# SyncE's queue in a fixed sequence, and new visit orders for the other engines

## The edit

SyncE no longer follows a string. Within a group it goes through the units in order: the rows of unit u + 3 are issued, and then the result of unit u - 2 is stored. (Before, the result of unit u - 2 went out first, and the rows of unit u + 3 after it.) In layer 0 the first rows of the next group stand ahead of the last two stores of this one. All 16 stores of the output come after everything else. The strings of TensorE, VectorE, ScalarE and GpSimd are replaced by other orders of the same letters; after the last letter `u` or `w` TensorE's string has 344 letters before and 411 after. The diff is cut to the parts that show this; the lines of TensorE's string are where layer 1's second group of units stands.

```diff
             "tensor": (
...
-                "cccaawwaaaaaaaarrrrrrrrmmmmnnnnuwmmnmnumnumnwtuunwutwwuuwtttttwwuuutmmmmttuvwwuwmmvvvuuwvtvwumnnnntt"
-                "llllltlttwwwnllttuumwwmvuutwwuvvvuvtvwunnttooowootouuttwouottwwuuwnvuuwwunvvvwwuvuvwtmmmmuuwwummlllw"
-                "wullulwmnnnnluulwwumnuwwuwmtuuwwutttttuuwwwtmmmmtwwuuvwwtnvvvnmnvmvntmooooottmoootttmnnnnvnntttnvvvt"
...
+                "cccaawwaaaaaaaarrrrrrrrmmmmuwnnnnuumwwuuwwuwmuuwmwnnuuwwuwmnuuwwmuuunwwuuwtnwuuwuuuwwwwuuwummmmuwwuw"
+                "mmuuwumwuumwwwnnnnuuuwwumuwwwnnuuwwuntwwuuwttmmmmtttwuuwuttvwwuutvvvuuvtwvmnwttlllwlltlwwlttnlvttvtv"
+                "vvtvmmttooonnnnoootottnomntttvmnvvvvtvntttlllttnlltlttlmmmmvlmvvvvtvmmnnnnttmnooooomotottnonttvtnmmm"
...
-            "sync": (
-                "uuwwuuuuuwwwwwuuuuuwwwwwuuuuuwwwwwuuuuuwwwwwuuuuuwwwwwuuuuuwwwwwuuuuuwwwwwuuuuuwwwuuuwwwwwuuuuuuwwww"
...
-                "uuwwuuuuuwwwwwuuuuuwwwwwuuuuuwwwwwlllllllluuuuuwwwwwuuuuuoooooooowwwwwuuuuuwwwwwuuuuuwwwwwuuulllllll"
...
@@ -1659,36 +1651,40 @@
                     sp.dma_start(unit_rows[i % 3][:, 2 * j:2 * j + 2, :, :].rearrange("p s k d -> p s (k d)"),
                                  block_of(row_dram[g], firsts[j])).then_inc(rows_in[i % 3], 16)
 
-            def experts(l, g, u, k):
-                if k == 0:
-                    if u == 0:
-                        clear_ends(l, g)
-                        for i in range(3):
-                            load_rows((l, g, i))
-                elif k == 4:
-                    use = (l, g, u)
-                    s = unit_lanes[u % 2]
-                    on.wait_ge(*s.by_scalar.at("y", *use))
-                    if l and u < 2:
-                        on.wait_ge(fetched[0], 16 * 2 * T * (g + 1) * (per_group // 2))
-                        on.wait_ge(fetched[1], 16 * 2 * T * (g + 1) * (per_group // 2))
-                    i = load_index(use) % 2
-                    sp.dma_start(y_dram[g][u * N:(u + 1) * N, :].rearrange("(s p) d -> p s d", p=P),
-                                 s.y[:].rearrange("p (s d) -> p s d", d=D)).then_inc(y_stored[i], 16)
-                elif k == 1 and u + 3 < units:
-                    load_rows((l, g, u + 3))
-
-            def ffn1(s, c, k):
-                if s in lasts and k == 8:
-                    on.wait_ge(*s.by_vector.at("ffn1", c))
-                    sp.dma_start(out_v[c], xc(c)).then_inc(store_sem, 16)
+            def store_result(use):
+                l, g, u = use
+                s, i = unit_lanes[u % 2], load_index(use) % 2
+                on.wait_ge(*s.by_scalar.at("y", *use))
+                if l and u < 2:
+                    on.wait_ge(fetched[0], 16 * 2 * T * (g + 1) * (per_group // 2))
+                    on.wait_ge(fetched[1], 16 * 2 * T * (g + 1) * (per_group // 2))
+                sp.dma_start(y_dram[g][u * N:(u + 1) * N, :].rearrange("(s p) d -> p s d", p=P),
+                             s.y[:].rearrange("p (s d) -> p s d", d=D)).then_inc(y_stored[i], 16)
+
+            def first_rows(l, g):
+                clear_ends(l, g)
+                for u in range(3):
+                    load_rows((l, g, u))
 
             for c in range(chunks):
                 sp.dma_start(xc(c), x_v[c]).then_inc(x_sems[c], 16)
-            visits = {"units": experts, "ffn1": ffn1}
-            for name, what in order("sync"):
-                if name in visits:
-                    visits[name](*what)
+            first_rows(0, 0)
+            for l in range(2):
+                for g in range(GROUPS):
+                    if l:
+                        first_rows(l, g)
+                    for u in range(units):
+                        if u + 3 < units:
+                            load_rows((l, g, u + 3))
+                        if u >= 2:
+                            store_result((l, g, u - 2))
+                    if l == 0 and g + 1 < GROUPS:
+                        first_rows(l, g + 1)
+                    for u in (units - 2, units - 1):
+                        store_result((l, g, u))
+            for c in range(chunks):
+                on.wait_ge(*lasts[c % 2].by_vector.at("ffn1", c))
+                sp.dma_start(out_v[c], xc(c)).then_inc(store_sem, 16)
 
         for program in (tensor_program, vector_program, scalar_program, pool_program, sync_program):
             program(Counted())
```

More of the change, by code:

```diff
@@ L376, in build @@
-                "llllltlttwwwnllttuumwwmvuutwwuvvvuvtvwunnttooowootouuttwouottwwuuwnvuuwwunvvvwwuvuvwtmmmmuuwwummlllw"
-                "wullulwmnnnnluulwwumnuwwuwmtuuwwutttttuuwwwtmmmmtwwuuvwwtnvvvnmnvmvntmooooottmoootttmnnnnvnntttnvvvt"
-                "vmmmmnnvttmmllltllttlmllttvtmnnnnnnvvvmvtvnttntooottnootottommmmvomvvvvtvmmnnnnttmnlllllmltlttnlnttt"
-                "vnntmmmmvvttvmtttvmmnnnntttvvmnnooomvvvoovonmmmmvonmmonlllmllmllmltnnnnttnntttnvttvvvvtnvtnooooottot"
-                "ottovttvvvvtvtlllllttltlttlvttvvvvtvtooooottotottovttvvvvtvtlllllttltlttlvttvvvvtvtooooottotottovttv"
+                "aaaabbbabbcccaaaccrrrraaaabbbacccrrrrrbbbbbcccaaaccbbbaaaaarrrrrcccbbbbbaaarrrrrcccbbbccaaaaarrrbbbb"
@@ new lines, in build @@
+                "cccbrrrrruwaaauuwwuuucccuuwwwcwuuwuaaacbbburrrrrwwwucccwuuwubbbauwwuwabwuuwucccbaaauwwwuwwcuuurrrrrw"
+                "wwuuwwaaacuuuauwwuwbbbawwuuucccwwuuwrrrrraaawuuwuuwwuwrrrwwuuuuwwuwwwuuuwwuuwwwuuuuuwwwwwuuuaaaauaww"
+                "uawbbbbwabauuwabubwwuuwbwwaabuuuuccccwwubbaaacaawcwcaaauubbbwbcubcuwwwuwwaaaaccbbbuurrrrrauwwcccuauc"
+                "awcwauuwaubbbbcccuwwuwbaawbuubwuccccbuuwwaaabwcaawbbuuwuaaarrrrrcuuwwcwbbbwcbuubcwccwwaaaabbbaaacccc"
+                "acabbbbbcccrrrrrbaabbaaabaabbccccaaaccbbbcbbcaaaacabbbccrrrrraarrrcccaaccaabbbbcccbuwubuwbaaawbauuab"
@@ new lines, in build @@
+                "uwwccccwuubbaaarrrrrwwcuuucubbbcwwubcwbcwuuuwaaaaubbbawwuwaccwawuuuaucccuwwcacwbbbbuuwaawcccurrrrrbu"
+                "wwbuwwbaaawauubaubwwuuwaaawbbccccuucwucuuwwcbbbwbcwbuucwuuccwwaaaaubbbrrrrrwawwuuauaucccwwacucwauuww"
+                "cccaawwaaaaaaaarrrrrrrrmmmmuwnnnnuumwwuuwwuwmuuwmwnnuuwwuwmnuuwwmuuunwwuuwtnwuuwuuuwwwwuuwummmmuwwuw"
+                "mmuuwumwuumwwwnnnnuuuwwumuwwwnnuuwwuntwwuuwttmmmmtttwuuwuttvwwuutvvvuuvtwvmnwttlllwlltlwwlttnlvttvtv"
+                "vvtvmmttooonnnnoootottnomntttvmnvvvvtvntttlllttnlltlttlmmmmvlmvvvvtvmmnnnnttmnooooomotottnonttvtnmmm"
@@ L381, in build @@
+                "mvvvvmmvmnmmlllllltllnnnnttnntttnmmmmvttvvvvntvntooommoottmotttmomottvtnnnnvvvvtvnnmmmmttmllltlllttn"
+                "tlttltnmvttnmtttmvvtttvvtvmvttvvvvtvttooonnnnvttlllvllvlvvltvltonmmmmottonnmtttonovtttvvvooovooovnom"
+                "olllmllmllmnnnnltnnnttntttnvttvvvvtvtooooottotottovttvvvvtvtlllllttltlttlvttvvvvtvtooooottotottovttv"
                 "vvvtvtlllllttltlttlvttvvvvvoooooooor"
@@ L383, in build @@
             "vector": (
[L384 to L397, removed]
+                "ababacbacaabcrabbcaararacbracrabbrcarbccrbcarbcbrbaacbrcaracbbracbabracbrcrbacrbaracbrrabcbacbcrabra"
@@ new lines, in build @@
+                "crrbabrccrabrcaauuuuwwwcarwbuuuauuccrwwwrwrwuuucbbcuubrbccwwwwwacauuuruubacbrawwwwwaauuurabruuwwwwwc"
+                "acbrruuuuwwwuwwcacraruuuubuawwwwwcrauuuuurawwwrwwruuurruuwwwwwuuuuuwwwwwuuuuuwwwwwaauuuuuwwwawbwbuuu"
+                "aabcauuwwwacabbawbwbuuuaubuwwwaabwcwabuuuaubbccabaacauwwwbacawbcwbcrauuubrcaubrucwwwbcrwcrwcbaabuuua"
+                "ucucabcawwwcawwcccuuuuaucbbaabwwwbwabwauuuubuccabraarabrwwwwabrwbrcuuuubcabucwwwbacbwcawbccbbaacbaca"
+                "bcracarccrbbacrraabcababcbbacaaabbaabccabcacbrbcbcrbcraabcrcrarcarcbarcabaccbcaaccbbcabuuuaububwwwwa"
@@ new lines, in build @@
+                "rawcbrabaruuubuabruwwwbccrwbwcauuucabcbuuacbwwwbwwuuubbcaauabccuwwwacwcawuuubcucarcaurcrwwwawcarwabb"
+                "rcuuubuauwwwbawabwcbaauuubcuubwwwabaccwbcwuuubucubacbwwwrcbacwrwuuubcrubcraauwwwcrawcwauuuaccuuaccaw"
+                "wwwawcaaaaraarararrrrrmmnnmnuuuuuwwwwwmmuuuuwwwuwwnnmmmuuuuuwwwwwmnnntuuuuunmwwwwwmuuunuumnwwwwwuuuu"
+                "ummnwwwwwuuuuummmwwwwwuuumuunnmmwwwwwttmtttuuuuuttwwwwwttvuuuuuvttvvvvltlwwwttnnnmmwllwlllttlnvnttvn"
+                "vvvvtotnotoottooonnttommmttvmmvmttvvvvtltltnnnmttllnntllltnlvmmvnttvvvvotottmmmoonnmmooomttottmvnnnv"
@@ L398, in build @@
+                "mmvvvvlmmmlnnmnllmmtllltntlttnnmttvttvnnnvvvvontotnmmtoottnmmmooonttmomttvmvmttvvvvltlttnnmmllttlllt"
+                "tlttnnntttvnnmmmttnvttnttvvvvotvttommvmmvvvvlttlvttvlllllvvvvlttoonntttmmooonnnttoovttovoovvvvlooonl"
+                "nonllmmmnlllmlttnntttnnnnttvttvvvvvotottoottooottovttvvvvvltlttllttlllttlvttvvvvvotottoottooottovttv"
                 "vvvvltlttllttlllttlvtvvvvvoooooooouw"
@@ L400, in build @@
             "scalar": (
[L401 to L414, removed]
@@ L415, in build @@
-                "tvvvvvooooooooaabbccrrrrrrrmmnntlloo"
+                "aabbaabaccabbcrcbcaaaaacaaarrrrrbbbbbccccbbbcccrrrrrcaaaaaaabbbbabbbrrrrrbcccccaaaaccacbbbbaababrrrr"
```

(31 more changed lines are left out.)

## What the kernel has to compute

```python
x = x + 0.5 * _L0_ffn_ref(_layernorm(x), ...)    # 8 experts, top 2, swiglu, plus a shared expert
x = x + _L0_attn_ref(_layernorm(x), ...)         # (q k^T) v, 32 heads of 4, group norm
x = x + 0.5 * _L0_ffn_ref(_layernorm(x), ...)    # the same weights again
x = x + 0.5 * _L1_ffn_ref(_layernorm(x), ...)    # 8 experts, top 1, gelu
x = x + _L1_attn_ref(_layernorm(x), ...)         # rope, M = M*f + g*k v^T, y = (q M)*o
x = x + 0.5 * _L1_ffn_ref(_layernorm(x), ...)
...
top1 = jnp.argmax(logits, axis=-1)
```

## The kernel as it stood

| | |
|---|---|
| median of 3 runs | 1935.23 us (1933.09 to 1946.53) |
| profiled execution, its own time | 1939.53 us |
| its span | 1937.5 us |
| TensorE (PE) busy | 1394.9 us, 72% |
| VectorE (DVE) busy | 1219.1 us, 63% |
| ScalarE (ACT) busy | 876.2 us, 45% |
| GpSimd (POOL) busy | 644.0 us, 33% |
| mean granted TensorE clock | 0.823 |
| chain that ended last | PE 42%, DVE 22%, issue 12%, another core or an unknown queue 10%, ACT 9% |
| SyncE's DMA queue | 57.31 MB, 10.0% of 16 engines' span |

### Its profile

The page is one execution under the profiler, slowest core; times in us unless marked ns, Lnnn a source line. Parts: engine busy times, 40 slices in busy tenths (PEclk is TensorE's granted clock), DMA queues, the critical chain, the costliest instruction groups (busy, mean ns, idle before and its releaser), DMA issues.

```text
span 1937.5 us, 36561 instructions
## 1 busy us (share of the span) xinstructions
PE 1394.9 (72%) x13253; PEld 1025.8 (53%) x13253; DVE 1219.1 (63%) x3862; ACT 876.2 (45%) x1481; POOL 644.0 (33%) x631
## 2 busy tenths in 40 slices
PE   0356687655867666677785268888887888989897
PEld 0224465434645444455563256666666666766665
DVE  5878664635767666667685375574665556756764
ACT  0343564433546322345463156475744334544543
POOL 0177433344234476543424551211233224100000
PEclk9976887777989866778897578898887677979998
DMA  7012222132112112222211211112100001000000
GB/s 234 3 43 63 85 80 73 55 104 71 55 55 67 40 41 59 68 60 62 66 58 45 84 50 39 46 48 58 37 26 18 18 18 28 9 5 13 7 13 12
DMA packets 132659, 97.58 MB, mean 50 GB/s; under 512 B 13203, under 2 KB 123939, under 8 KB 132230
## 3 DMA queue, kind: packets, MB, share of 16 engines
q1 hardware_dynamic: 111654, 57.31, 10.0%
q0 software_dynamic: 16384, 33.59, 6.0%
q10 hardware_dynamic: 4448, 4.34, 0.7%
HBM read 46.96 MB, written 48.23 MB: 49 GB/s over the span
## 4 chain that ended last, share of the span: by engine, by line
PE 42%; DVE 22%; issue 12%; another core or an unknown queue 10%; ACT 9%; POOL 4%; DMA 1%; SPq 0%; POOLq 0%; DVEq 0%; ACTq 0%
PE bank L645 7%; PE bank L705 4%; PE bank L510 3%; PE bank L662 3%; PE bank L682 2%; PE bank L861 2%; PE sums L878 2%; POOL rows L1592 2%; DVE heads_store L910 2%; PE bank L674 1%; POOL y_in L1610 1%; PE bank L468 1%; DVE x L942 1%; PE bank L498 1%
## 5 line engine op out<-in xcount | busy, mean ns | idle before, releaser
L1610 POOL DMA_INDIRECT y_in<-ys,r_result x256 | 268.5, 1049 | 265.8 <-DVE x L942 155.3
L1592 POOL DMA_INDIRECT rows<-store,r_slot x256 | 257.9, 1008 | 165.7 <-DVE r_slot L1097 82.0
L645 PE MATMUL bank<-u_xp_even,w_hi 128*128 128x256 f16 x640 | 128.0, 303 | 54.9 <-ACT u_xp_even L1371 24.3
L645 PE MATMUL bank<-u_xp_odd,w_hi 128*128 128x256 f16 x640 | 122.2, 294 | 36.6 <-ACT u_xp_odd L1371 27.2
L1563 POOL TENSOR_TENSOR rstd_head<-ve_head,half_neg 128x4 f32<-128x4 f32 x48 | 52.2, 1088 | 247.4 <-DVE ve_head L904 246.5
L705 PE MATMUL bank<-w_packed,heads_store 128*128 128x128 f32 x512 | 93.5, 335 | 17.6 <-DVE heads_store L1228 14.6
L645 PEld LDWEIGHTS bank<-u_xp_even,w_hi 128*128 x640 | 65.9, 108 | 76.1 <-issue 62.7
L510 PE MATMUL bank<-heads_store,w_hi 128*128 128x512 f16 x256 | 100.4, 482 | 6.0 <-DVE r_lg L964 3.3
L705 PEld LDWEIGHTS bank<-w_packed,heads_store 128*128 128x128 f32 x512 | 84.0, 232 | 29.0 <-DVE heads_store L1228 10.6
L645 PE MATMUL bank<-u_xp_even,w_lo 128*128 128x256 f16 x320 | 96.7, 302 | 0.0
L1563 POOL TENSOR_TENSOR rstd_front<-ve_front,half_neg 128x4 f32<-128x4 f32 x16 | 16.9, 1054 | 237.8 <-DVE ve_front L904 237.7
(11 more groups left out here) (350 smaller groups left out, 3847.9 us busy)
## 6 DMA issues: line engine op xcount, KB each, us to landing
u_rows<-rows SPq DMA_DIRECT2D x160, 128.0 KB
ys<-u_y_even SPq DMA_DIRECT2D x40, 256.0 KB
ys<-u_y_odd SPq DMA_DIRECT2D x40, 256.0 KB
x<-x_dram SPq DMA_DIRECT2D x16, 256.0 KB, 8.2
rows<-store,r_slot POOLq DMA_INDIRECT x256
rows<-blank SPq DMA_DIRECT2D x32, 128.0 KB
y_in<-ys,r_result POOLq DMA_INDIRECT x256
out_dram<-x SPq DMA_DIRECT2D x16, 256.0 KB
```

What stands on the lines that cost most here:

```text
L645: ins = pe.matmul(B[:, of_block[j]], of_expert(wp, e, 2 * part + which), s.xp[:, xp, of_block[j]], start=(n == 0), stop=(n == 2))
L1592: pool.indirect_dma_start(row_dram[g], bass.IndirectOffsetOnAxis(route.slot[g][:, i, t:t + 1].bitcast(U32), 0), rows[g][:, t, :, :].rearra ...
L1610: pool.indirect_dma_start(fetch.y[i][:, t, k, :], None, y_dram[g], bass.IndirectOffsetOnAxis(route.result[g][:, k, t0 + t:t0 + t + 1].bitc ...
```

## Measured

Run time went up by 0.82%.

Over 11 runs each, the median is 1943.5 us before and 1957.37 us after (1953.04 to 1962.55). The ratio is 1.0082, with a 95% interval of 1.0061 to 1.0104: slower by 0.8%. (With more runs the kernel before lies 8 us above the median of three that was known.) The profiled execution took 1965.05 us, its span is 1963.2 us; TensorE is busy 1406.3 us (72%), VectorE 1220.9 (62%), ScalarE 862.4 (44%), GpSimd 642.8 (33%), and the mean granted clock is 0.81.

The account below looks back on a forecast made before the run. The prediction took TensorE as the busiest engine, with the change acting on SyncE's queue and the engines' job order. From 1935 us it took about 8 for the queue and nothing for the near-neutral strings: 1927 us, range 1885 to 1965.

Parts of the forecast that it names:

- The queue: SyncE's queue: rows ahead of the store and outputs last bring at most 18 us, about 8 expected.
- The largest number: SyncE's 546.2 us before the output's stores: only 8.7 us fall between 1000 and 1400 us, where units still run.
- The strings: Layer 1's units packed earlier: about 106 us of TensorE work moves into the tail, close to neutral.
- The forecast of the tail's growth: Tail behind the last unit: 67 more TensorE visits at 1.58 us each, about 106 us.
- The strongest way to a slower time: Layer 1's last units at 70% TensorE: 212 instead of 178 us, time near 1961 us; slower by over 1%: chance 0.22.
- The rival, a bad order of the other work: Late strings, from an experiment's forecast: the others' new order costs the time; old order gives below 1.025; no chance given.
- the prediction's word that TensorE's wait between the groups stems from routing: Between layer 1's groups: TensorE's 31.2 us wait stems from routing, which stays.

Follow-up runs that it names:

- The queue alone: SyncE's new fixed sequence with the four old strings of the other engines, against the kernel before: 1938.16 us, ratio 0.996.

## Afterwards

### Why the prediction was wrong

**The main cause.** The change is slower because its new strings let the last 20 units of layer 1 run ahead and leave work behind them that had run beside them: 67 of TensorE's visits (steps of a job, one letter each). Beside the units these visits had cost 77 us; in the tail, the stretch behind the last unit, they cost 103 us. With the new strings only behind the routing of that group (the late strings) the kernel measured 1.0073 of the kernel before; with them only in front of it, 0.9981; with SyncE's new sequence and no new string, 0.996. So SyncE's sequence gained 7 to 8 us and the late strings cost 22 us on top of it (1938.16 without them, 1960.37 with them); the two make up, within 2 us, the 14 us by which the change is slower.

**The queue: its size was right, its way is not shown.** The prediction held that rows ahead of stores and outputs last could bring at most 18 us, probably 8, because TensorE waits only 9.3 us for rows however long SyncE stands. The queue alone gained 0.4%, some 8 us (interval 0.9933 to 0.9987). But TensorE's waits for rows, from which the bound was taken, fell only from 9.3 to 7.8 us, so where the gain comes from is open, and that it came so near to 8 us is partly luck. The largest number, 546 us of waits before the output's stores, meant as little as was said: after the change it was 639 us.

**The strings: the step that failed.** The prediction took the tail's average per visit as the price of the moved work on both sides, saw TensorE busy 83% in the units' stretch and 85% in the tail, and called the move close to neutral: what the tail gains, 106 us, the units' stretch gives back. The tail did grow by 103 us. The units' stretch gave back only 77 us; it took 210 us, and not the 178 us that, by its reckoning, a neutral move would have left. An average share doesn't price what is taken away. The stretch went from 287 us with 238.5 busy to 210 us with 159.9 busy, so 79 us of work left and the idle time stayed, 48.5 and 50.1 us: beside the units the visits had cost their own TensorE time and no more. In the tail they cost more than their work: from 545.5 us with 464.9 busy to 648.2 us with 551.3 busy, 86 us of busy time (at a granted clock of 0.81 instead of 0.83, means between the 1.2 and the 2.4 GHz level) and 16 us of new idle time.

The two kernels that differ in the late strings alone, both with SyncE's new sequence, show the same without the queue's part: the units' stretch gave back 77.1 us, 77.9 of it work, with the idle time at 45.6 and 46.4 us; the tail took 101.5 us more, 83.5 of work and 18.0 of idle time. Per visit that is 1.15 us taken out and 1.51 us put in, and 67 times the difference is 24 us in the profiles, 22 us by the medians.

**A count that was off.** The visits behind the last unit are 380 before and 447 after; the 344 and 411 given ahead of the prediction leave out the string's last line of 36 letters, which is the same in both. The difference of 67 stands; the average was then 1.44 and not 1.58 us a visit. The forecast of the tail's growth, 106 us, came out near the measured 103 us only because the average was too high.

**The strongest way to a slower time is what came.** It put the units' stretch at 212 us and the kernel at 1961 us; measured were 210 us, and a median of 1957.4 us. Its reason, that units with less other work between them run TensorE thinner, was right in direction: TensorE's share of their stretch fell from 83% to 76%. It did not fall to the 70% that was assumed, and the work left there was 160 us and not 148; the two errors cancel, so that 212 came so near is partly luck. The share goes no lower, either: with all units ahead of the other late work TensorE was still busy 75% of their 138 us. There the tail grew by 142.5 us for 66 more visits, 2.16 us each, while the stretch gave back 72 us, about 1.1 each, and the kernel measured 1.0446. So each further visit taken from beside the units is worth about the same there and costs more behind them.

**The rival, a bad order of the other work, is not borne out.** With all units first and the rest in the order of the kernel before the kernel measured 1.0525, no better than with the rest in the change's order (1.0446). That is shown for this extreme; the change's own mixture with the old order of the rest was not measured, so for the change itself this rival is unlikely and not excluded. Its traces speak against it for the later part of the tail at least: the last 3701 matmuls took 295.5 us before, the last 3746 took 298.2 us after.

The Trainium skill, in "Perfetto Trace Analysis", section Optimization Strategy, says that where the most-contended engine changes over time, performance "may be improved by interleaving those regimes". Here TensorE is the busiest engine of the units' stretch and of the tail, so that condition is not met by the averages of the two stretches; interleaving paid all the same, as seen from the other side: taking part of it away cost 0.8%, and taking all of it away 4.5%.

**What stays open.** The 16 us of new idle time in the change's own tail is explained only in part. Most of it stands before the recurrence's products of `sums`, where TensorE pauses, at most 1.1 us at a time, and the profile shows nothing that it waits for (us, times, longest; the tail before, then after):

```profile
PE sums L878 <- issue: 2.7, 4, 1.0
...
PE sums L870 <- issue: 14.3, 27, 1.1
```

Without the new late strings these pauses come to 2.3 to 2.7 us in the tail and 5.9 to 7.1 us in the whole execution, with them to 13.9 to 15.0 us, all in the tail. So a part moved with the work and some 7 to 9 us are new; why was not tested. In the extreme run, with all units first, the chain through GpSimd's reciprocal root and VectorE's normalization is plain (TensorE waited 30.4 us for it in the first 102 us of the tail); in the change's tail that wait did not grow (13.3 us before, 12.9 us after).

### What to carry to other kernels

Work moved from one stretch to another has two prices, and a stretch's busy share is neither of them: ask what the work costs where it is taken from (here, beside a job full of waits, its own time and no more) and what it costs where it goes (here, behind that job, its own time and new waits). Two kernels that differ in the move alone give both prices: compare the lengths of each stretch. Finishing a stage early is no gain if its end isn't what the rest waits for; and a queue with hundreds of us of waits may be worth only a few us.

### What the runs showed of the hardware

SyncE's issue of eight clears of 128 KB, ahead of the first rows of a group, can stretch manyfold. After the change they took 4.28 us between the groups of layer 0, 4.71 us ahead of layer 1's first group, and 25.02 us between the groups of layer 1 (columns: start, length, queue, line, operation, tiles, count):

```profile
392.14 4.28 SPq L1635 DMA_DIRECT2D rows<-blank  x8
...
763.53 4.71 SPq L1635 DMA_DIRECT2D rows<-blank  x8
...
1068.71 25.02 SPq L1635 DMA_DIRECT2D rows<-blank  x8
```

In all eight profiled kernels the fourth issue took 20.1 to 25.1 us and the other three 4.3 to 8.4 us. GpSimd's indirect transfers alone don't explain it: GpSimd issued them about one per 1.3 us both around 1070 us and around 765 us, and it had no instruction around 392 us.

In these 25 us begin a wait of VectorE of 20.8 us and one of TensorE of 31.1 us, which are there before the change too (20.9 and 31.2 us). VectorE's ends with the clears:

```profile
1093.78 0.19 DVE L1143 SCALAR_TENSOR_TENSOR r_row<-bank,block_at 1x40 int32<-1x40 f32 x1 [20.81 <-remote]
```

That is 0.05 us after the end of the issue at 1093.73 us; in seven of the eight kernels it is 0.03 to 0.07 us after it, in the eighth 0.76 us. Yet the only wait that the kernel puts before this instruction is for a table from TensorE, whose last matmul ended at 1073.7 us. What holds SyncE and VectorE was not tested, so the prediction's word that TensorE's wait between the groups stems from routing is not shown.
